# Two router prologues fused into rounds of eight tiles, constants loaded once, and filler products on TensorE

**Profile.** How to read it: one execution, slowest core, us unless ns; L and a number is a source line. 1 busy time by engine, 2 the same in 40 slices (tenths; PEclk the granted TensorE clock), 3 DMA queues, 4 the chain that set the end, 5 groups by cost and what they waited for, 6 DMA issues and landing times. The chain is left out here.

```text
span 1506.0 us, 35402 instructions
## 1 busy us (share of the span) xinstructions
PE 1196.5 (79%) x9904; PEld 846.0 (56%) x9905; DVE 1064.3 (71%) x2322; ACT 826.3 (55%) x1961; POOL 610.2 (41%) x715
## 2 busy tenths in 40 slices
PE   4578787838799999363699898989997587999991
PEld 3266566735599999131233333333334455999991
DVE  4599988676366666484989797979950563666665
ACT  4435644523266666252278787878885232666660
POOL 0077767820177777100012122222223211677771
PEclk9678988958699999566599999999998566999996
DMA  2000000026011111276112121211200160111116
GB/s 77 0 1 1 0 0 1 1 61 225 11 49 51 52 51 47 82 233 187 24 25 46 25 46 25 42 28 25 45 5 4 53 232 10 45 52 51 51 51 175
DMA packets 83527, 82.53 MB, mean 55 GB/s; under 512 B 17666, under 2 KB 67714, under 8 KB 83430
## 3 DMA queue, kind: packets, MB, share of 16 engines
q1 hardware_dynamic: 69478, 59.19, 14.2%
q0 software_dynamic: 9728, 19.94, 4.1%
q10 hardware_dynamic: 4224, 2.10, 0.5%
HBM read 51.89 MB, written 29.23 MB: 54 GB/s over the span
## 5 line engine op out<-in xcount | busy, mean ns | idle before, releaser
L2019 DVE TENSOR_REDUCE ag_cand<-ag_pM 128x8 f32<-128x1024 f32 (+2 forms) x288 | 339.0, 1221 | 47.2 <-PE ag_pM L1846 21.4
L1975 ACT ACTIVATE ag_Pt<-ag_pS 128x512 f32<-128x512 f32 x576 | 309.7, 600 | 83.8 <-PE ag_pS L1864 77.6
L720 POOL DMA_INDIRECT f_xg<-h_rows,f_source x152 | 147.5, 970 | 162.1 <-DVE f_source L1076 109.9
L1838 PE MATMUL ag_pM<-a_k,a_q 48*128 48x128 bf16 (+3 forms) x1152 | 175.2, 292 | 29.1 <-DMA a_k<-qk_parts 17.1
L1864 PE MATMUL ag_pS<-a_q,a_k 51*128 51x512 bf16 (+3 forms) x768 | 189.2, 339 | 10.2 <-issue 9.1
L1904 PE MATMUL ag_pO<-ag_Pt,a_vg 128*32 128x256 f32 (+2 forms) x2304 | 181.7, 399 | 0.4 <-POOL ag_Pt L1797 0.4
L1797 POOL TENSOR_SCALAR_AFFINE_SELECT ag_Pt<-ag_Pt 128x512 f32<-128x512 f32 (+1 forms) x96 | 75.7, 789 | 231.2 <-ACT ag_Pt L1975 230.0
L1864 PEld LDWEIGHTS ag_pS<-a_q,a_k 51*128 51x128 bf16 x768 | 56.7, 95 | 139.6 <-ACT ag_Pt L1975 114.3
L1838 PEld LDWEIGHTS ag_pM<-a_k,a_q 48*128 48x128 bf16 x1152 | 65.3, 98 | 52.4 <-DVE ag_cand L2019 29.2
L1296 DVE SCALAR_TENSOR_TENSOR f1e_act_r<-f1e_pA,f1e_w,f1e_gl 128x128 f32<-128x128 f32 x228 | 66.0, 345 | 38.4 <-ACT f1e_gl L1256 38.4
L564 DVE SCALAR_TENSOR_TENSOR m_acc<-m_pre,m_conv_w,m_acc 128x512 f32<-128x512 f32 x96 | 88.7, 924 | 0.6
(11 more groups left out here) (351 smaller groups left out, 2818.4 us busy)
## 6 DMA issues: line engine op xcount, KB each, us to landing
f_W<-in_We SPq DMA_DIRECT2D x8, 1152.0 KB, 11.1
qk_parts<-aq_part SPq DMA_DIRECT2D x16, 384.0 KB, 2.9
a_q<-qk_parts SPq DMA_DIRECT2D x32, 192.0 KB, 3.8
a_k<-qk_parts SPq DMA_DIRECT2D x32, 192.0 KB, 4.2
f_We<-in_We SPq DMA_DIRECT2D x8, 576.0 KB, 12.4
aq_back<-results SPq DMA_DIRECT2D x16, 256.0 KB, 3.2
qk_parts<-aq_part SPq DMA_DIRECT2D x16, 256.0 KB, 3.5
st_back<-results SPq DMA_DIRECT2D x16, 256.0 KB, 5.3
```

The lines of the kernel that those rows point to most:

```text
L720: nc.gpsimd.indirect_dma_start(sh.xg[j % UNROLL][:], None, sh.h_dram, bass.IndirectOffsetOnAxis(ap=sh.source[:, j:j + 1], axis=0)).then_in ...
L1838: t = nc.tensor.matmul(pM[p][:, r, at * P:(at + count) * P], q[s][rows, j, qt * P:(qt + 1) * P], k[s][rows, j, first * P:(first + count) * ...
L1975: nc.scalar.activation(Pt[u % UNIT_SLOTS][:, r, :], pS[slot][:], ACT.Exp, scale=SCALE).then_inc(s_taken, 1)
L2019: nc.vector.tensor_reduce(out, src, AX, ALU.max).then_inc(m_taken, 1)
```

**Timings so far.**

| what | value |
|---|---|
| time, median of 3 runs (lowest to highest) | 1502.85 us (1498.97 to 1508.33) |
| the profiled execution's own time | 1507.77 us |
| its span in the trace | 1506.0 us |
| mean granted TensorE clock | 0.858 |
| TensorE (PE) products busy | 1196.5 us, 79% of the span |
| VectorE (DVE) busy | 1064.3 us, 71% |
| ScalarE (ACT) busy | 826.3 us, 55% |
| GpSimd (POOL) busy | 610.2 us, 41% |

**Reference program.**

```python
x = L0_attn_a_u                                   # (4, 1024, 128)
x = x + mamba(layernorm(x))                       # ends: y*rsqrt(mean(y*y)+eps)*norm_w @ W_out.T
x = x + ffn(layernorm(x))
x = x + attn(layernorm(x))                        # ends: combined @ out_w.T + out_b
x = x + ffn(layernorm(x))

def ffn(x):
    xf = x.reshape(-1, 128)
    ys = geglu(xf @ Ws1 + bs1) @ Ws2 + bs2        # shared expert, every token
    logits = (xf @ Wr + br) / 1.5
    top_val, top_idx = top_k(logits, 2)           # 2 of 12 experts
    w = one_hot(top_idx) * softmax(top_val)
    ...
    return ys + sum over the chosen experts of w * expert(xf)
```

**Patch.** The last addition of `mamba_scan` and the whole of `attn_out` move into `ffn_route`. There every engine goes through four rounds of eight tiles: add the residual, take the statistics, form the scales, normalise, transpose, logits, with the transposes and logits one round behind. ScalarE normalises instead of VectorE, and one copy of the transposed rows is kept where there were two. TensorE multiplies 256 columns twice ahead of each set of four transposes or products; the result is overwritten unread. The constants of `ffn_route`, `attn_qkv` and `attn_out` are loaded once in `mamba_inputs`. The attention's output is laid out by tile, so the heads need no gathering, and the bias `bo` is added by GpSimd at the start of `attn_groups`. In the inversion of the list the token number is multiplied in by GpSimd instead of VectorE, and `at_tile` and `token_at` have the slot tile innermost.

The diff, cut to its core:

```diff
 # mamba_inputs: 21 constants more
+            for dst, name in sh.KEPT:
+                sp.dma_start(dst[:], args[name]).then_inc(kept_in, 16)
+            for dst, name in sh.KEPT_SPREAD:
+                sp.dma_start(dst[:], args[name].partition_broadcast(P)).then_inc(kept_in, 16)
 # mamba_scan
-            for t in range(TILES):
-                nc.vector.scalar_tensor_tensor(X[:, t, :], proj[:, t, :], rms[:, t:t + 1], X[:, t, :], ALU.mult,
-                                               ALU.add).then_inc(res_done, 1)
 # ffn_route, TensorE
+            def warm(bank):
+                for k in range(2):
+                    nc.tensor.matmul(bank[:, 0:2 * P], sh.ident_bf[:], sh.le[:].bitcast(BF16), start=True, stop=True)
+            def comb_transpose(n):
+                if n >= 2:
+                    pe.wait_ge(comb_ready, n - 1)
+                warm(pH[n % 2])
+                b, c = n // 2, n % 2
+                for j in range(GROUP):
+                    heads = sh.comb[:, c * GROUP + j, b * (HEADS // HG):(b + 1) * (HEADS // HG), :].rearrange("p g c -> p (g c)")
+                    t = nc.tensor.transpose(pC2[n % 2][:, j, :], heads, sh.ident[:])
+                t.then_inc(comb_psum, 1)
+            def residual(n):
+                pe.wait_ge(comb_ready, n + 1)
+                if n >= 2:
+                    pe.wait_ge(res_added, (n - 1) * RES_ADDS)
+                warm(pH[2 + n % 2])
+                for j in range(GROUP):
+                    t = nc.tensor.matmul(pR[n % 2][:, j, :], cT[n % 2][:, j, :], sh.Wo[:], start=True, stop=True)
+                t.then_inc(res_psum, 1)
+            def h_transpose(n):
+                if n >= 2:
+                    pe.wait_ge(hT_ready, n - 1)
+                warm(pT[n % 2])
+                pe.wait_ge(h_ready, n * GROUP + GROUP)
...
+            def logits(n):
+                pe.wait_ge(hT_ready, n + 1)
+                if n >= 2:
+                    pe.wait_ge(logits_ready, n - 1)
+                warm(pY[n % 2][:].rearrange("p j d -> p (j d)"))
...
+            for q in range(ROUNDS + 1):
+                if AFTER_ATTENTION and q < ROUNDS:
+                    comb_transpose(2 * q)
+                    comb_transpose(2 * q + 1)
+                    residual(2 * q)
+                    residual(2 * q + 1)
+                if q >= 1:
+                    h_transpose(2 * q - 2)
+                    h_transpose(2 * q - 1)
+                    logits(2 * q - 2)
+                    logits(2 * q - 1)
-                for k in range(PORTION):
-                    last = nc.tensor.matmul(pM, at_place[:, c, :, k], token_at[:, c, :, :, k], start=(c == 0 and k == 0),
+                for k in range(c * PORTION, (c + 1) * PORTION):
+                    last = nc.tensor.matmul(pM, at_place[:, c, :, k - c * PORTION], token_at[:, k, :, :], start=(k == 0), stop=(k == CHOICES - 1))
 # ffn_route, ScalarE
+            for q in range(ROUNDS + 1):
+                if AFTER_ATTENTION and q < ROUNDS:
+                    comb_copy(2 * q)
+                    comb_copy(2 * q + 1)
+                if q >= 1:
+                    h_copy(2 * q - 2)
+                    h_copy(2 * q - 1)
+                if q < ROUNDS:
+                    deviations(q)
+                    normalised(2 * q)
+                    normalised(2 * q + 1)
 # ffn_route, VectorE (residuals: the mamba addition in the first router, x += pR in the second)
+            for q in range(ROUNDS + 1):
+                if q < ROUNDS:
+                    residuals(2 * q)
+                    moments(2 * q)
+                    residuals(2 * q + 1)
+                    moments(2 * q + 1)
+                    scales(q)
+                if q >= 1:
+                    biased_logits(2 * q - 2)
+                    biased_logits(2 * q - 1)
...
-                    op = mark(nc.vector.tensor_tensor(onehot[:, c, :, :], nos[:], at[:, part].unsqueeze(1).broadcast_to(
-                        [P, size, PORTION]), ALU.is_equal))
-                nc.vector.tensor_tensor(token_at[:, c, 0, :, :], at_tile[:, c, :, :], choice_no[:, part].unsqueeze(1).broadcast_to(
-                    [P, SLOT_TILES, PORTION]), ALU.mult).then_inc(at_choice, 1)
+                mark(nc.vector.tensor_tensor(at_tile[:, part, :], tile_no_bf[:].unsqueeze(1).broadcast_to([P, PORTION, SLOT_TILES]),
+                                             spread(slot_at[1][:, part], SLOT_TILES), ALU.is_equal))
 # ffn_route, GpSimd
+            for c in range(PORTIONS):
+                part = slice(c * PORTION, (c + 1) * PORTION)
+                pool.wait_ge(route, ROUTE_PLACED + 2 * c + 1)
+                nc.gpsimd.tensor_tensor(token_at[:, part, 0, :], at_tile[:, part, :],
+                                        spread(choice_no[:, part], SLOT_TILES), ALU.mult).then_inc(at_choice, 1)
 # attn_groups, GpSimd
+            for n in range(TILES // GROUP):
+                x = sh.X[:, n * GROUP:(n + 1) * GROUP, :]
+                nc.gpsimd.tensor_tensor(x, x, sh.bo[:].unsqueeze(1).broadcast_to([P, GROUP, D]), ALU.add).then_inc(biased, 1)
 # attention
-        attn_out(nc, sh, args)
```

More of the change, by code:

```diff
@@ L735, in ffn_route @@
         rstd = sb("rstd", [P, TILES])
-        eps = sb("eps", [P, 1])
+        shift = sb("shift", [P, TILES])
+        rms = sb("rms", [P, TILES])
         h = sb("h", [P, 2, GROUP, D])
-        hTs = sb("hTs", [P, 2, GROUP * P])
         hT, Ws1, bs1, Ws2 = sh.ffn_hT, sh.Ws1, sh.bs1, sh.Ws2
[L740 to L751, removed]
+        bs2, Wr, br, rev, le, ones = sh.bs2, sh.Wr, sh.br, sh.rev, sh.le_bf, sh.ones_bf
+        tile_no, tile_no_bf, place_no_bf, choice_no = sh.tile_no, sh.tile_no_bf, sh.place_no_bf, sh.choice_no
+        part_no, spare, eps = sh.part_no, sh.spare, sh.eps
+        cT = [sb(f"cT{s}", [P, GROUP, P]) for s in range(2)]
         slot = sb("slot", [P, CHOICES], U32)
@@ L779, in ffn_route @@
         pH = [ps(f"pH{i}", [P, GROUP * P]) for i in range(2 * KS)]
+        pC2 = [pH[s][:].rearrange("p (j n) -> p j n", j=GROUP) for s in range(2)]
+        pR = [pH[2 + s][:].rearrange("p (j n) -> p j n", j=GROUP) for s in range(2)]
         pL = [one(pY[s][:, 0:1, 0:GROUP * EXPERTS]) for s in range(2)]
@@ L812, in ffn_route @@
         STEPS = TILES // GROUP
[L813 to L817, removed]
+        ROUND = 2
+        RES_ADDS = 1 if tag == "f2" else GROUP
+        ROUNDS = STEPS // ROUND
+        AFTER_ATTENTION = tag == "f2"
         ROUTE_DIFF, ROUTE_TAKEN, ROUTE_PLACED, ROUTE_SOURCE = 13, 12, 37, 50
@@ L823, in _ @@
         def _(sp):
[L824 to L833, removed]
+            for n in range(STEPS):
+                sp.wait_ge(h_ready, n * GROUP + GROUP)
+                sp.dma_start(rows(sh.h_dram)[:, n * GROUP:(n + 1) * GROUP, :], h[:, n % 2, :, :]).then_inc(h_out[n % 2], 16)
             for e in range(0, EXPERTS, 3):
@@ L845, in _ @@
         def _(pool):
-            nc.gpsimd.memset(eps[:], EPS).then_inc(consts, 1)
             nc.gpsimd.memset(taken[:], 0.0).then_inc(consts, 1)
-            pool.wait_ge(w_in, W_LOADS)
             nc.gpsimd.tensor_copy(place_nos[:], spread(place_no_bf[:], PORTION)).then_inc(nos_ready, 1)
[L851 to L858, removed]
+            for n in range(STEPS):
+                pool.wait_ge(h_ready, n * GROUP + GROUP)
+                x = X[:, n * GROUP:(n + 1) * GROUP, :]
+                nc.gpsimd.tensor_tensor(x, x, bs2[:].unsqueeze(1).broadcast_to([P, GROUP, D]), ALU.add).then_inc(biased, 1)
+            for c in range(PORTIONS):
[3 more added lines that the diff above has]
+                                        spread(choice_no[:, part], SLOT_TILES), ALU.mult).then_inc(at_choice, 1)
             for s in range(2):
@@ L867, in _ @@
         def _(pe):
[L868 to L883, removed]
@@ new lines, in residual @@
+            def residual(n):
[11 more added lines that the diff above has]
+                pe.wait_ge(h_ready, n * GROUP + GROUP)
+                for j in range(GROUP):
+                    t = nc.tensor.transpose(pT[n % 2][:, j * P:(j + 1) * P], h[:, n % 2, j, :], sh.ident[:])
+                t.then_inc(hT_psum, 1)
@@ new lines, in logits @@
+            def logits(n):
[3 more added lines that the diff above has]
+                warm(pY[n % 2][:].rearrange("p j d -> p (j d)"))
+                for j in range(GROUP):
+                    t = nc.tensor.matmul(pL[n % 2][:, j * EXPERTS:(j + 1) * EXPERTS],
+                                         hT[:, (n * GROUP + j) * P:(n * GROUP + j + 1) * P], Wr[:], start=True, stop=True)
+                t.then_inc(logits_psum, 1)
@@ L934, in _, with comb_copy @@
         def _(act):
[L935 to L945, removed]
+            def comb_copy(n):
+                act.wait_ge(comb_psum, n + 1)
+                if n >= 2:
+                    act.wait_ge(res_psum, n - 1)
+                nc.scalar.copy(cT[n % 2][:], pC2[n % 2]).then_inc(comb_ready, 1)
@@ new lines, in deviations, with normalised @@
+            def deviations(q):
```

(54 more changed lines are left out.)

203 lines of the change are left out of this document (64 added, 139 removed).

**After the run.** The edit saved 3.2% of the run time.

The kernel with the change took 1458.18 us (median of 4 runs, 1453.05 to 1463.98). The kernel before, beside it, took 1505.59 us (4 runs, 1498.97 to 1513.83). The ratio is 0.9684, with a 95% interval from 0.962 to 0.9747. The profiled execution took 1456.86 us, with a span of 1455.1 us and a mean granted clock of 0.881 (before: 1506.0 us and 0.858).

What follows compares the result with a forecast made beforehand. It took the stretches into both routers as limited by passes run in turn, TensorE almost idle ahead of the first. Minus 15, 10, 8 and 2 us sum to minus 35, giving 1468 us, range 1446 to 1490.

Steps and rivals of the forecast that it cites:

- The routers, predicted minus 8 in all: In each router, contiguous moving operand for the last products and a VectorE pass given to GpSimd: minus 4 us each.
- GpSimd's multiplication as a loss: In the routers, part of the opposing case: GpSimd's multiplication delays each portion; no size of its own.
- the rival for the other side: No clock won, longer hand-overs, serial ScalarE, GpSimd delays: ends at 1518 us; slower by over 1% had chance 0.06.
- The second prologue, predicted minus 15: Ahead of the second router, passes overlap in four rounds of eight tiles: 66.6 us becomes 47 to 59, minus 15.
- ScalarE as the serial link: In the rounds, part of the opposing case: ScalarE becomes their serial link; no size of its own.
- The first prologue, predicted minus 10: Ahead of the first router, rounds hold only VectorE's 7 to 8 us each: minus 10 us.
- Constants kept, predicted minus 2: At the attention's start, constants kept on chip spare about 2 us.

**Why the prediction was right or wrong.**

The prediction said 1468 us, with a range from 1446 to 1490 and 0.79 on faster by over 1%. The kernel took 1458.18 us, 3.2% faster by the ratio of 0.9684. The direction and the range held. Five stretches carry the change: the first prologue (from the last copy of the state-space layer's projection to the first reduction of the router's logits), the second (from the attention's last reciprocal to the same reduction), the two routers behind them (up to the first transposition of an expert's input), and the first expert loop with the attention's start. The sum of the terms was minus 35 us, and these stretches gave minus 47.4. The gap of 12 us lies mainly in one term, the routers, and the others missed by less.

**The main cause** of the gain has two parts of about equal size in the traces, 18.2 us in the routers and 18.8 us ahead of the second one.

- **The routers' last products read their moving operand contiguously.** Put alone into the kernel before, the new inversion of the slot list (contiguous operand, token number multiplied in on GpSimd) took it from 1503.51 to 1487.02 us. With the old inversion put back into the change the kernel took 1475.95 us, 17.8 us above the change's 1458.18. With the multiplication on VectorE and the operand still contiguous the time was 1456.11 us. So the layout is enough, and the change of engine has no gain that the time shows.
- **The output projection and the statistics ahead of the second router are one stage instead of two.** By the time, the change without the new inversion took 1475.95 us, 27.6 below the 1503.51 before, and that holds this stretch, the first prologue and the constants together. The share of this stretch is read from traces. With the change's instructions in two passes over the 32 tiles, first projection, addition and statistics, then normalisation, transposes and logits, the second prologue took 49.7 us, against 48.9 in the change (46.3 and 46.6 in two more traces of the same prologue) and 67.7 before. Its first pass, projection to statistics, took 17.9 us where it had taken 38.8. The kernel before waited 4.52 us for a load, ran steps of 3.61 us one at a time, most of them at half clock, and began 6.28 us of statistics after the last of them. The two traces split these 20.9 us. The first transposition of the heads started 4.5 us after the attention's last reciprocal in the kernel before, and 1.1 us after it in the two passes. From there to the end of the last addition it took 27.7 and 16.0 us, and from there to the end of the statistics 6.6 and 0.8 us. So 3.4 us are the earlier start, 11.7 the shorter steps, and 5.8 the statistics that now run among the steps.

Point by point:

- **The routers, predicted minus 8 in all: measured minus 18.2** (57.0 to 48.5 and 58.1 to 48.4). This is the term that was sized wrong, and its mechanism was right. The prediction took minus 4 in each router, "since shared work surrounds" the products. That holds for the first 16 of them. The other 48 stand in a row, 13.68 us, while VectorE waits 10.29 us for their end with nothing else to do. The time from the first product to VectorE's use of the result was 21.5 us before and is 13.0 us now, and these 8.5 us are most of the 9.7 that the stretch lost. The products' whole busy time fell from 18.3 to 6.8 us in the first router, 11.5 us, and the stretch gained 8.5 of it. From the timeline of the second router before:

```profile
1243.68 4.66 PE L928 MATMUL f2r_pT<-f2r_token_at,f2r_at_place 128*128 128x152 bf16 x16
...
1251.45 13.68 PE L928 MATMUL f2r_pT<-f2r_token_at,f2r_at_place 128*128 128x152 bf16 x48
...
1265.17 0.24 DVE L1072 SCALAR_TENSOR_TENSOR f2r_row_f<-f2r_pT,f2r_spare 128x76 f32<-128x76 f32 x1 [10.29 <-PE f2r_pT L928]
```

- **GpSimd's multiplication as a loss, in the rival for the other side: it cost nothing in the time.** A portion takes 3.13 us where VectorE took 0.79, and TensorE waits 4.5 us for it in each router. But with the choices no longer innermost VectorE would take 1.42 us itself, and with VectorE doing it TensorE waited 4.5 us as well.
- **The second prologue, predicted minus 15, at 47 to 59 us: measured minus 18.8, at 48.9 us.** The rounds took 9.8 to 11.5 us, within the 9.5 to 12.5 forecast. The reason given held only in part, so that the size came out near is partly luck. The prediction put the gain down to passes that overlap. The statistics do run among the projection's steps, which is worth 5.8 us. The overlap of this work with the normalisation and the logits, which is what the rounds add, was worth 0.8 us (3.4 against the shortest trace of this prologue). The earlier start (3.4 us) and the shorter steps of the projection (11.7 us) are the larger part, and the prediction named neither the load nor the pairing of steps; of the clock it only gave a range, from full to half. Two prices in its round were low: a normalisation on ScalarE took 0.40 us and not 0.26, and a round has two additions of 0.69 us and not one. It also put TensorE as the limit at half clock because of the added products. TensorE in fact waited 10.5 us for ScalarE's copies, which stand behind eight normalisations of 3.18 us. With the normalisations on VectorE the stretch fell to 40.1 us.
- **ScalarE as the serial link, the other half of the rival: it was there and it cost 6.2 to 8.8 us in the second prologue**, far too little to turn the result. It is bought back partly in the first prologue, where the same move saves 4.5 us.
- **The first prologue, predicted minus 10: measured minus 6.7** (46.4 to 39.7 us). The rounds took 7.5 to 7.8 us, within the 7 to 8 forecast, and here the overlap is the cause: with the two passes apart the stretch took 50.1 us, and the time rose by 12.5 us to 1470.7. What the sum had too small were the ends. The first normalisation starts 8.4 us into the stretch (299.0 to 307.42), and 8.5 us follow the start of the last round (330.19 to 338.7).
- **The clock.** The products that nobody reads were to hold it. In the first prologue it stayed at 0.50, 1.2 GHz, with TensorE busy for 20.59 of 22.70 us. In the second it was 0.74 to 0.96 in the change and 0.64 to 0.78 without those products, and that stretch took 48.9 us with them (46.3 and 46.6 in two more traces) and 47.6 without. Without them the kernel took 1456.21 us. The prediction gave them no term of their own in the sum, and no gain or loss by them shows in the time.
- **Constants kept, predicted minus 2: measured minus 3.7** in the stretch that holds the attention's start (213.8 to 210.1 us; the two kernels that are the one before with one edit had 214.7). Of these, 3.5 us lie between the expert loop's last transposition and the attention's first addition (21.1 to 17.6 us), where four loads of constants stood ahead of the load of the experts' results in the queue, 1.8 us, and that load was used 5.4 us after its issue in place of 3.7. Putting two of the loads back, `Wo` and `bo` in the second router, cost 2.4 us in the medians and 4.8 us in the second prologue, of which 4.3 us are TensorE's wait.

What stays open: how much of the 11.7 us of the steps is the clock and how much the pairing of steps. Six steps of 3.61 us, at the 2.27 us of full clock, would be 8.0 us less; that is an estimate from the two step times. In the kernel before with `Wo` and `bo` loaded early, so that TensorE does not wait for them, the projection ran at full clock from its second step on, with steps of 2.27 us, and the second prologue was 9.7 us shorter in its trace. The median of ten runs was only 2.7 us lower, at a ratio of 0.9982 [0.9947, 1.0016]. The two-pass run is one trace too, so the 17.9 us at a clock of 1.00 may not be what each execution gets.

**What to carry to other kernels.**

When a row of instructions is the last that an engine waits for, its saved time counts in full: look at what the waiting engine does meanwhile before a gain is discounted. A fusion does several things at once (overlap, no block change, no late load), and only separating the passes again tells which of them paid; here the overlap of the two passes paid 10.4 us in one stretch and 0.8 to 3.4 in the other. Products that nobody reads are a guess to be tested by leaving them out, which is an edit of a few lines.

**What the runs showed of the hardware that was not expected.**

**With a strided moving operand the product's time did not follow the clock.** 152 columns of bf16 with neighbours 32 bytes apart took 291 ns in a stretch of the kernel before with a granted clock of 0.95 (16 products in 4.66 us) and 285 ns in one at 0.62 (48 in 13.68 us). Contiguous, they took 77 ns at a clock of 1.00 and 139 ns at 0.50, in these windows of the change (the columns are length, then busy time and count of PE, PEld, DVE, ACT and POOL, then clock, DMA share and GB/s):

```profile
1201.30:1202.70 1.40, 1.40 (x19) 1.30 (x18) 1.05 (x2) 1.33 (x2) 0.00 (x0) 1.00 0.00 0
1212.10:1214.40 2.30, 2.23 (x16) 1.97 (x16) 0.01 (x1) 0.00 (x0) 0.00 (x0) 0.50 0.00 0
```

So with the stride something other than the clock set the product's time. The other operand, the weights that are loaded ahead of each product, lies 32 bytes apart in both kernels, and a load took 147 ns before and 148 after (medians), so the gain is the moving operand's. The Trainium skill, page "SBUF — State Buffer", section "Door 1: The DMA port swizzle", says that SBUF has lines of 16 bytes and that each access that crosses to a new line pays a penalty. By that, every element of the strided operand is on a line of its own, and the trace agrees for the moving operand, with 285 ns against 77 (139 at the lower clock). For the weights it shows no penalty of that size: in the change 15 loads at the 32-byte stride took 1.08 us beside the products of 77 ns.

**Additions of VectorE stretched beside GpSimd.** The residual addition of four tiles in the first prologue of the change takes 1.13 us, and 3.10 us when two additions of GpSimd, 1.27 and 1.26 us, run beside it, in this timeline:

```profile
307.31 1.13 DVE L1028 SCALAR_TENSOR_TENSOR all_X<-all_big,f1r_rms,all_X 128x128 f32<-128x128 f32 x4
...
309.15 1.27 POOL L827 TENSOR_TENSOR all_X<-all_X,all_bs 128x512 f32<-128x512 f32 x1 [7.16 <-ACT f1r_h L967]
309.26 3.10 DVE L1028 SCALAR_TENSOR_TENSOR all_X<-all_big,f1r_rms,all_X 128x128 f32<-128x128 f32 x4
...
310.68 1.26 POOL L827 TENSOR_TENSOR all_X<-all_X,all_bs 128x512 f32<-128x512 f32 x1 [0.27 <-ACT f1r_h L967]
...
316.65 1.44 POOL L827 TENSOR_TENSOR all_X<-all_X,all_bs 128x512 f32<-128x512 f32 x1 [4.70 <-ACT f1r_h L967]
316.99 0.87 DVE L1034 BATCH_NORM_STATS2 f1r_stats<-all_X 128x6 f32<-128x128 f32 x4
```

The statistics, with one operand, keep their 0.87 us beside such an addition. In the second router the compare of one portion went from 1.42 to 2.84 us beside GpSimd's multiplication. Over the first prologue the additions grew from 8.5 us before to 13.6 us. The Trainium skill says in the same page, section "Who interferes with whom", that a VectorE instruction with two SBUF inputs contends with a GpSimd instruction that reads SBUF, while one with at most one, outside the 2-port perf modes, does not. The trace agrees, with 1.13 to 3.10 us for the first kind and 0.87 us unchanged for the second.
